# Attention rows stored behind two operand stacks, and the routing threshold's search in straight code with a 16-bit key for its first half

**Trace summary.** How to read it: one execution, slowest core, us unless ns; L and a number is a source line. 1 busy time by engine, 2 the same in 40 slices (tenths; PEclk the granted TensorE clock), 3 DMA queues, 4 the chain that set the end, 5 groups by cost and what they waited for, 6 DMA issues and landing times. The chain is left out here.

```text
span 1596.4 us, 20249 instructions
## 1 busy us (share of the span) xinstructions
PE 1433.3 (90%) x6938; PEld 684.8 (43%) x6938; DVE 897.7 (56%) x2129; ACT 798.4 (50%) x1459; POOL 468.4 (29%) x464
## 2 busy tenths in 40 slices
PE   5999999999999999998999999999871399999994
PEld 2233343333433245544333343343321277777773
DVE  4888788887887746552343544543536723222294
ACT  1466656565566642332886777777750012222250
POOL 4212123121231024323113213311301135554564
PEclk9799999999999999999998999999995599999997
DMA  8546274452643024135257537744614015544552
GB/s 143 79 67 89 59 84 78 64 83 60 88 66 54 20 63 122 29 74 83 33 87 93 84 63 94 104 73 74 80 45 170 24 33 142 143 135 116 161 166 72
DMA packets 130907, 135.65 MB, mean 85 GB/s; under 512 B 20654, under 2 KB 118326, under 8 KB 130806
## 3 DMA queue, kind: packets, MB, share of 16 engines
q1 hardware_dynamic: 121878, 120.33, 41.0%
q0 software_dynamic: 7920, 13.12, 3.8%
q10 hardware_dynamic: 1008, 0.92, 0.2%
HBM read 54.61 MB, written 24.64 MB: 50 GB/s over the span
## 5 line engine op out<-in xcount | busy, mean ns | idle before, releaser
L551 DVE TENSOR_REDUCE a_neg_max<-a_max 128x1 f32<-128x512 f32 x512 | 324.3, 682 | 67.6 <-PE a_max L758 64.9
L363 ACT ACTIVATE arena<-a_score 128x512 f32<-128x512 f32 x512 | 279.4, 598 | 143.9 <-PE a_score L779 143.1
L1787 ACT ACTIVATE c_probs<-c_score 128x512 f32<-128x512 f32 x512 | 268.0, 619 | 51.7 <-PE c_score L2074 50.8
L758 PE MATMUL a_max<-k_stack,q_stack 97*128 97x512 bf16 x512 | 201.6, 396 | 9.1 <-DVE a_neg_max L551 4.9
L779 PE MATMUL a_score<-q_stack,k_stack 100*128 100x512 bf16 x512 | 196.2, 386 | 10.7 <-ACT arena L363 9.4
L2074 PE MATMUL c_score<-q_stack,k_stack 96*128 96x512 bf16 x512 | 156.6, 391 | 9.5 <-issue 4.2
L2919 PE MATMUL e_ps_y<-d_w,e_hT 128*128 128x256 f32 x640 | 143.7, 386 | 4.1 <-DVE e_y L2798 3.2
L2672 ACT ACTIVATE e_hT<-e_ps_h,d_b 128x640 f32<-128x640 f32 x64 | 50.8, 793 | 192.1 <-PE e_ps_h L2904 192.1
L2904 PE MATMUL e_ps_h<-e_xT,d_w 128*128 128x320 f32 x512 | 141.3, 437 | 0.5 <-ACT e_xT L2665 0.5
L2088 PE MATMUL c_pv<-c_probs,arena 128*32 128x512 f32 x1024 | 140.1, 620 | 0.0
L793 PE MATMUL a_pv<-arena,a_v_ones 128*32 128x512 f32 x1024 | 137.0, 608 | 0.4 <-ACT a_sums L342 0.4
(11 more groups left out here) (421 smaller groups left out, 1959.2 us busy)
## 6 DMA issues: line engine op xcount, KB each, us to landing
d_w<-mw SPq DMA_DIRECT2D x16, 1024.0 KB, 8.5
k_stack<-a_parts SPq DMA_DIRECT2D x96, 128.0 KB, 5.6
q_stack<-a_parts SPq DMA_DIRECT2D x96, 128.0 KB, 5.0
k_stack<-c_parts SPq DMA_DIRECT2D x84, 128.0 KB, 6.3
q_stack<-c_parts SPq DMA_DIRECT2D x84, 128.0 KB, 7.5
q_stack<-fw SPq DMA_DIRECT2D x16, 512.0 KB, 4.1
a_ctxT<-ctxT SPq DMA_DIRECT2D x8, 512.0 KB, 3.7
a_values<-a_sums SPq DMA_DIRECT2D x128, 32.0 KB, 2.0
```

What stands on the lines that cost most here:

```text
L363: nc.scalar.activation(probs[:, kc, hh, :], ps_score[hh % 2][:], ACT.Exp, scale=SCALE).then_inc(probs_ready, 1)
L551: nc.vector.tensor_reduce(neg_max[:, (v // HG) % 2, s, v % HG:v % HG + 1], ps_max[(4 * v + s) % MX_RING][:], AX.X, ALU.max, negate=True).t ...
L758: nc.tensor.matmul(ps_max[(4 * v + s) % MX_RING][:], q_stack[par][0:K_MAX, v, s * P:(s + 1) * P], k_stack[par][0:K_MAX, v, :], start=True, ...
L1787: nc.scalar.activation(probs[:, kc, hh, :], ps_score[hh][:], ACT.Sigmoid, scale=SCALE).then_inc(probs_ready, 1)
```

**Old kernel.**

| what | value |
| --- | --- |
| median of 3 runs | 1598.1 us (1597.26 to 1598.67) |
| the profiled execution | 1598.15 us, span 1596.4 us |
| PE busy | 1433.3 us (90% of the span) |
| DVE busy | 897.7 us (56%) |
| ACT busy | 798.4 us (50%) |
| first scan of the search starts | 1210.50 us |
| last round's reduction starts | 1244.76 us |
| scans of the search (L2360) | 3 in each of 15 rounds |
| one row store, issues to memory | 1051.79 us and 1052.20 us |
| the following keys 0 stack, issue | 1066.59 us |
| the following keys 1 stack, issue | 1076.01 us |
| `n_rows` and `sum_rows` stores, issue to landing | 3.0 us and 4.0 us |

**Reference program.**

```python
qh = _layernorm(qh, gq, bq) * scale            # sigmoid cross-attention, 16 heads of 16
kh = _layernorm(kh, gk, bk)
attn = sigmoid(einsum('bhqd,bhkd->bhqk', qh, kh))
x = x + (attn @ vh) @ Wp.T + bp

h = layernorm(x)                               # mixture: two experts per token
logits = h @ Wr + br
top_vals, top_idx = top_k(logits, 2)
w = softmax(top_vals)
cap = 640                                      # ceil(4096 / 8 * 1.25)
key_mat = where(top_idx == expert, w, NEG)
kv, ki = top_k(key_mat, cap)                   # per expert the 640 tokens of largest weight
xe = h[tok]; y = gelu(xe @ W1 + b1) @ W2 + b2
out = layernorm(scatter_add(y * gate) + h)
```

**Modification.** In the sigmoid attention the store of the rows of batch b-1 is issued behind the stacks of keys 0 and queries 0 instead of ahead of them. In `route` the 15 rounds are written out on VectorE and TensorE; a bf16 copy of the upper halves of the keys is made once, and the first seven rounds scan it (writing bf16) instead of the 32-bit keys; the shift of `digit` stands ahead of the wait for TensorE's sum.

```diff
@@ sigmoid_attention, SyncE
                         sp.wait_ge(score_ready, b * 64)
-                        rows_to_dram(b - 1)
                     for k in range(4):
+                        if k == 2 and not first:
+                            rows_to_dram(b - 1)
                         stack(b + 1, 1 - par, k)
@@ route
-    ROUNDS, UNROLLED = BITS // DIGIT, 5
+    ROUNDS = BITS // DIGIT
+    HIGH_ROUNDS = (BITS - 16) // DIGIT
+        keyT_high = sb("keyT_high", [P, HALVES * P], BF16)
@@ route, VectorE
+            halves_of_bits = keyT[:].rearrange("p h n -> p (h n)").bitcast(BF16).rearrange("p (n two) -> p n two", two=2)
+            step_of(V.tensor_copy(keyT_high[:], halves_of_bits[:, :, 1]))
-            with dve.Fori(0, ROUNDS // UNROLLED) as i:
-                for j in range(UNROLLED):
-                    step_in = Chain(search, i * (STEPS * UNROLLED) + STEPS * j)
-                    step_in(V.tensor_tensor(candidate[:], repeated(threshold[:].bitcast(I32), (0, TRIED + 1)),
-                                           digit[:], ALU.bitwise_or))
-                    for m in range(TRIED):
-                        step_in.beside(V.tensor_scalar(
-                            (taken, above, ties)[m][:].rearrange(scanned), keyT[:].rearrange(scanned),
-                            candidate[:, m:m + 1].bitcast(F32), 0.0, ALU.is_ge, ALU.add, accum_out=counts[:, m:m + 1]))
-                    dve.wait_ge(counted, i * UNROLLED + (j + 1))
-                    step_in(V.scalar_tensor_tensor(
-                        reached[:], ps_count[:, 0:TRIED + 1], float(CAP), candidate[:].bitcast(F32), ALU.is_ge, ALU.mult))
-                    step_in.beside(V.tensor_scalar(digit[:], digit[:], DIGIT, None, ALU.logical_shift_right))
-                    step_in(V.tensor_reduce(threshold[:], reached[:], AX.X, ALU.max))
+            hits = [of[:].rearrange(scanned) for of in (taken, above, ties)]
+            high_hits = [of.bitcast(BF16)[:, 0:HALVES * P] for of in hits]
+            step_in = Chain(search)
+            for r in range(ROUNDS):
+                high = r < HIGH_ROUNDS
+                step_in(V.tensor_tensor(candidate[:], repeated(threshold[:].bitcast(I32), (0, TRIED + 1)),
+                                       digit[:], ALU.bitwise_or))
+                for m in range(TRIED):
+                    step_in.beside(V.tensor_scalar(
+                        (high_hits if high else hits)[m], keyT_high[:] if high else keyT[:].rearrange(scanned),
+                        candidate[:, m:m + 1].bitcast(F32), 0.0, ALU.is_ge, ALU.add, accum_out=counts[:, m:m + 1]))
+                step_in.beside(V.tensor_scalar(digit[:], digit[:], DIGIT, None, ALU.logical_shift_right))
+                dve.wait_ge(counted, r + 1)
+                step_in(V.scalar_tensor_tensor(
+                    reached[:], ps_count[:, 0:TRIED + 1], float(CAP), candidate[:].bitcast(F32), ALU.is_ge, ALU.mult))
+                step_in(V.tensor_reduce(threshold[:], reached[:], AX.X, ALU.max))
@@ route, TensorE
-            with pe.Fori(0, ROUNDS // UNROLLED) as i:
-                for j in range(UNROLLED):
-                    pe.wait_ge(search, i * (STEPS * UNROLLED) + (STEPS * j + 1 + TRIED))
-                    per_expert(same, counts[:], ps_count).then_inc(counted, 1)
+            for r in range(ROUNDS):
+                pe.wait_ge(search, STEPS * r + 1 + TRIED)
+                per_expert(same, counts[:], ps_count).then_inc(counted, 1)
```

**Predicted.** It took TensorE and ScalarE to pace the sigmoid attention and one waiting chain to bound the search. Loop -1.3, shift -1.2, key copy +0.3 and store 0 gave -2.2 us, so 1595.9 us, range 1592.0 to 1599.3.

**After the run.** Run time stayed within half a per cent, down by 0.49%.

The changed kernel took 1592.04 us (median of 15 runs, 1586.84 to 1600.68) against 1598.1 us (15 runs, 1592.1 to 1610.0): a ratio of 0.9951 with a 95% interval of 0.993 to 0.9972. By the medians, whose own ratio of 0.9962 lies inside that interval, that is 6 us less. Single runs of either kernel spread by 14 to 18 us, so one run says little.

The account below looks back on a forecast made before the run.

Parts of the forecast that it names:

- scans made faster by bf16: Routing search: if bf16 halved the columns' time, each of 21 scans would save 0.13 us, 2.8 us more.
- the row store's new place: Sigmoid attention: storing the rows between queries 0 and keys 1 was put at 0 us.
- TensorE and ScalarE set the pace: Sigmoid attention: these two engines set the pace and the row store is off the path.
- gives nothing: Sigmoid attention: the store was done some 10 us ahead of the first stack on idle DMA queues; leaving saves nothing.
- The search: Routing: one waiting chain, so its saving should reach the end in full; -1.3 - 1.2 + 0.3 = -2.2 us.
- the shift that now runs ahead of TensorE's sum: Search rounds: the shift costs 0.08 us a round; hidden ahead of TensorE's sum it saves 15 x 0.08 = 1.2 us.
- the two turns of the loop: Search: each turn delays the next candidate 0.53 us; with a first round 0.17 us longer, writing out saves about 1.3 us.
- the added copy: Search: the added copy of the keys costs about 0.3 us.
- bf16 keys: Search scans: bf16 leaves the accumulating form's time of one column in 1.04 ns as it is, chance 0.7.
- The feared loss: Sigmoid attention: rows land late, VectorE and TensorE wait about 1 us at step 1 of six batches, giving 1602 us.
- The estimate: Sigmoid attention: 1 MB of rows behind 1.5 MB of stacks finishes at 1084 to 1088 us, ahead of 1089.54.
- That stacks 1 would come later without cost: Sigmoid attention: stacks 1 come 3 to 4 us later and are needed eight steps later; put at 0.

**Why the prediction was wrong.**

The prediction forecast 1595.9 us, 2.2 us less than before, and held a time within 0.2% of before to be likelier than a gain beyond that. The kernel took 1592.04 us, 6 us less, a gain clear of the noise. The direction was right, the size was not. That the time still falls just inside the stated range (from 1592.0 us) is luck: the one larger gain that the prediction named, scans made faster by bf16 (2.8 us more), did not come.

**The main cause of the measured gain is the row store's new place, which the prediction put at 0.** With the store moved alone the kernel took 1594.22 us against 1600.2 us, a ratio of 0.996 (0.9928 to 0.9992), 6.0 us less by the medians, where the search alone took 1598.78 us. The failed step is the sentence that TensorE and ScalarE set the pace in the sigmoid attention and that leaving the old place "gives nothing" because the DMA queues were idle there. The old place was indeed idle. But the prediction looked at what the store leaves and at when it finishes, and not at what it pushes back: the stacks of keys 0 and queries 0 are what the next batch needs first, and the 1 MB of rows now stands in the queue between them and the copies of keys 1, which are needed only eight steps later. And the last copies of queries 0 are on the path. At six of the seven boundaries between two batches TensorE sat idle until queries 0 had landed, for 0.95 to 2.05 us in the trace of before. The landing of queries 0 came 0.74 us sooner on average after the change (15.06 us against 15.80 us from the first issue), earlier in each of the six batches that store rows, and the two waits over 1.7 us went, each of which had been followed by 3.4 us at half clock and 1.6 us more until the next stack was issued. In the pair of traces the landings are worth 3.4 us and the slow clock behind the two waits 3.1 us.

That it is keys 1's copies that matter, and not the rows, was shown by holding keys 1 back until queries 0 had landed, with the store at its old place: 1594.1 us against 1600.2 us, ratio 0.9951 (0.9926 to 0.9975), with a landing of 15.08 us. In the first batch, which has no rows to store, the landing was shorter only with keys 1 held back: 15.17 us (15.40 before, 15.5 to 15.6 in the other changed kernels). With the rows stored at both places the landing was 15.22 us, so the early store was not the harm. What the copies share on their way, the DMA engines alone or also the partitions they write, was not told apart. How large the effect is, is less sure than that it exists: among runs with a mean granted clock of 0.950 or more, the store moved alone took 1592.7 us and keys 1 held back 1594.1 us, against 1596.0 us before. The rest of the 6 us goes with slow clock being rarer, and how much of that is chance stays open.

The Trainium skill, page "DMA: Bandwidth & Descriptors", section "Two DMAs through the same engine are not ordered", says that within one queue of one DMA engine descriptors start in order but are pipelined. The runs agree in so far as queries 0 landed 0.7 us sooner with keys 1 kept back; taken as strictly one after another, queries 0 could not have gained from what stands behind it.

**The search** was forecast at 2.2 us and measured 2.1 us (from the copy of the keys to the scan behind the search 35.66 us before, 33.58 us after). Its terms held: the round fell from 2.23 to 2.16 us by the shift that now runs ahead of TensorE's sum (0.07 us a round where 0.08 had been put), the two turns of the loop of 0.5 us are gone, and the added copy takes 0.35 us where 0.3 had been put. With the search changed alone the time was 1598.78 us against 1600.2 us, ratio 0.9981 (0.9952 to 1.0009), which agrees with 2 us but does not show it by itself.

**bf16 keys** were forecast, with a chance of 0.7, to leave the scans as they are. They did: 0.48 us for 256 columns in either type. The page "VectorE: DVE Perf Modes" of the Trainium skill, section "The perf-mode tier table", gives a plain `tensor_scalar` its 4x mode in bf16 and its 2x mode in fp32. The accumulating form showed no such step between the types, and it is slower than the plain one: in the trace of before a plain `tensor_scalar` on 256 fp32 columns took 0.28 us. So the bf16 keys brought nothing and cost the 0.35 us of their copy.

**The feared loss**, rows landing so late that VectorE waits at step 1 of each batch, did not come: the rows were in memory 4 us before `xn` was written anew. The estimate had them there 17.4 to 21.4 us behind the first copy of keys 0, and they were there after 17.8 us.

**That stacks 1 would come later without cost** also held, but by less than the 3 to 4 us forecast: keys 1 landed 0.7 to 2.2 us and queries 1 0.3 to 1.5 us later than before, each against the first copy of keys 0, and TensorE waited for neither. With keys 1 held back until queries 0 had landed keys 1 came 1.0 to 4.0 us later, and the kernel was faster, not slower.

**What to carry to other kernels.**

A DMA moved to a new place in a queue can act on its new neighbours, also on those ahead of it: here the transfer ahead landed 0.7 us sooner. Ask which transfer's last byte somebody waits for, and keep transfers that are not urgent out of flight until it has landed; an added wait on the issuing engine did as much here as the moved store. A busy share near 90% with only short idle gaps doesn't mean that the matmuls set the pace: a gap of 1 us that comes at every batch boundary is a path through the DMA. And an instruction's faster forms must be read from a trace of the very form, here the accumulating one.

**What the runs showed that was not expected.**

- A wait's cost can be more than the wait. Waits at a boundary between two batches of up to 1.2 us were followed by full clock; those of 1.69, 1.74 and 2.05 us (the first in the kernel with the search alone changed, the others in the kernel before) were each followed by 3.4 us at half clock (1.78 to 1.85 us for eight value matmuls that else take 1.07 us). It is no rule: a wait of 2.46 us in the last batch was followed by full clock in the kernel before, and the same wait by 3.4 us at half clock in the kernel after. And at the start of the stage, 3 us behind an idle time of 1.2 us, every trace has 3.4 or 6.8 us at half clock.
- Slow clock also comes without such a wait. In every trace TensorE ran at half clock for 6.8 us or more from step 10 of some batch on (steps count from 0; 841 to 851 us before, 841 to 848 us after, 1005 to 1016 us with the store alone moved, 841 to 852 us with keys 1 held back). Such a batch took 55.5 us where the stretch was 6.8 us long, 57.0 us where it was 10 us, and 60 us where it was 17 us, instead of 54.7. The kernel with the search alone changed had three such stretches, the longest from 897 to 914 us. The kernel after had short ones of 3.4 us in five further batches, at the same step, at no visible cost: those batches still took 54.3 to 54.8 us. Before each of these stretches but the two longest TensorE waits 0.5 us for VectorE. What starts them stays open.
- The spread of 14 to 18 us between runs of one kernel goes with the granted clock: in 31 runs of the kernel before, those with a mean of 0.944 or less took 1604.9 to 1611.7 us, those with 0.950 or more 1594.5 to 1600.0 us. That the stretches above make the difference is likely, but only one run of each kernel has a trace.
- The row stores, 1 MB, took 3.0 and 4.0 us each from issue to landing alone, and 8.4 and 9.2 us behind the two stacks of keys 0 and queries 0 (the batch whose keys 0 is issued at 1061.47 us).
